# Third expert product kept by token half in one bank, with a new instruction order and more idle products, in an encoder kernel on 8 cores

## The diff under test

1. `hidden2` puts its results by token half (`bank(u, c ^ j)` for `bank(u, j)`), so that one bank holds one half of the tokens with the two experts of a pair on the two halves of the partitions. The shares, the negated biases and the weights that spread the shares (`pick`) follow the same order.
2. `expert_out` is then two matmuls over 128 rows, one per token half, into one bank, in place of four over 64 rows into two. `moe_copy` reads that bank, and VectorE's `moe` is gone.
3. The shares of images 0 and 1 arrive in four transfers with one semaphore per image, in place of two transfers and a semaphore per pair.
4. All engines' lists and BANK_USES are made anew, with the accesses that VectorE and GpSimd share kept apart. The number of `wake` calls goes from 6 to 21. (The change's own words are 24 idle products.)

```diff
             def expert_out(b, q):
...
                 u = use(b, "moe")
-                for c, rows in enumerate(HALVES):
-                    for j in range(2):
-                        out_w = w3 if j == c else other_w3
-                        mm = pe.matmul(bank(u, c)[HALVES[c ^ j], 0:HALF], out_w[rows, q, :],
-                                       scaled[rows, 2 * q + j, :], start=(c == 1 and q == 0), stop=(q == PAIRS - 1))
+                for h, tokens in enumerate(HALVES):
+                    mm = pe.matmul(bank(u)[tokens, 0:HALF], (w3, other_w3)[h][:, q, :], scaled[:, 2 * q + h, :],
+                                   start=False, stop=(q == PAIRS - 1))
                 mm.then_inc(pairs_done, 1)
...
             def hidden2(b, q):
...
                     for c in range(2):
-                        mm = pe.matmul(bank(u, j)[HALVES[c], 0:HALF], w2[rows, q, HALVES[j]], act1[rows, b % 2, q, c ^ j, :],
+                        mm = pe.matmul(bank(u, c ^ j)[HALVES[c], 0:HALF], w2[rows, q, HALVES[j]], act1[rows, b % 2, q, c ^ j, :],
...
             def moe_copy(b, p):
...
-                act.activation(moe_t[:, b % 2, cols], bank(u, 1)[:, cols], ACT.Copy).then_inc(moe_copied, 1)
+                last = p == len(FINAL_PARTS[b]) - 1
+                act.activation(moe_t[:, b % 2, cols], bank(u)[:, cols], ACT.Copy
+                               ).then_inc(read[u.bank] if last else moe_copied, 1)
...
-            def moe(b, p):
-                u = use(b, "moe")
-                dve.wait_ge(moe_copied, parts_until(FINAL_PARTS, b, p))
-                cols = slice(FINAL_PARTS[b][p].start * ROWS, FINAL_PARTS[b][p].stop * ROWS)
-                last = p == len(FINAL_PARTS[b]) - 1
-                dve.tensor_tensor(moe_t[:, b % 2, cols], bank(u)[:, cols], moe_t[:, b % 2, cols], ALU.add
-                                  ).then_inc(read[u.bank] if last else moe_added, 1)
...
             def load_shares(b):
...
-                by_pair = share_rows[SENT.index(b)].rearrange("(q j) (h n) -> q (j h) n", j=2, h=2)
-                for q in range(PAIRS):
-                    for rows, blocks in ((HALVES[0], slice(0, 4, 3)), (HALVES[1], slice(1, 3))):
-                        sp.dma_start(spread[rows, b % 2, q, :, :],
-                                     by_pair[q, blocks, :].unsqueeze(0).broadcast_to([D, 2, HALF])
-                                     ).then_inc(spread_loaded[b][q], 16)
+                by_half = share_rows[SENT.index(b)].rearrange("(q j) (h n) -> j h q n", j=2, h=2)
+                for c, rows in enumerate(HALVES):
+                    for h in range(2):
+                        sp.dma_start(spread[rows, b % 2, :, h, :],
+                                     by_half[c ^ h, h].unsqueeze(0).broadcast_to([D, PAIRS, HALF])
+                                     ).then_inc(spread_loaded[b], 16)
...
# TensorE's list, first part
-            embed(0, 0)
-            embed(0, 1)
             wake(0, 0)
             wake(0, 1)
             wake(0, 2)
             wake(0, 3)
+            wake(0, 4)
+            embed(0, 0)
+            wake(0, 5)
+            embed(0, 1)
+            wake(0, 6)
+            wake(0, 7)
+            prepare_turned(0)
+            wake(0, 8)
             embed(1, 0)
-            prepare_turned(0)
-            wake(0, 4)
-            prepare_first(0)
+            wake(0, 9)
+            prepare_score(0)
+            wake(0, 10)
             norm1_turned(0, 0)
             norm1_turned(0, 1)
-            prepare_score(0)
+            wake(0, 11)
             embed(2, 0)
             query(0)
-            prepare_expert(0)
+            wake(0, 12)
+            wake(0, 13)
+            wake(0, 14)
             scores(0, 0)
+            wake(0, 15)
             scores(0, 1)
-            embed(3, 0)
+            wake(0, 16)
             scores(0, 2)
-            norm1_turned(1, 0)
+            wake(0, 17)
             scores(0, 3)
+            wake(0, 18)
             scores(0, 4)
-            wake(0, 5)
+            wake(0, 19)
             scores(0, 5)
             scores(0, 6)
             shift(0, 0)
+            embed(3, 0)
+            scores_t(0, 0, TILED)
+            scores_t(0, 1, TILED)
+            shift(0, 1)
+            norm1_turned(1, 0)
...
```

More of the change, by code:

```diff
@@ L136 @@
[L136 to L152, removed]
@@ L202 @@
[L202 to L207, removed]
-    (3, ("shift", 0), 2, 1),
+    (0, ("wake", 0), 5, 1),
+    (0, ("wake", 1), 7, 1),
+    (0, ("wake", 2), 2, 1),
+    (0, ("wake", 3), 4, 1),
+    (0, ("wake", 4), 0, 1),
+    (0, ("embed", 0), 3, 1),
+    (0, ("wake", 5), 6, 1),
+    (0, ("embed", 1), 4, 1),
+    (0, ("wake", 6), 6, 1),
+    (0, ("wake", 7), 7, 1),
@@ new lines @@
+    (0, ("turned",), 0, 1),
+    (0, ("wake", 8), 4, 1),
+    (1, ("embed", 0), 5, 1),
+    (0, ("wake", 9), 0, 1),
+    (0, ("score_w",), 4, 1),
+    (0, ("wake", 10), 2, 1),
+    (0, ("norm1", 0), 3, 1),
+    (0, ("norm1", 1), 0, 1),
+    (0, ("wake", 11), 2, 1),
+    (2, ("embed", 0), 6, 1),
+    (0, ("query",), 4, 2),
+    (0, ("wake", 12), 1, 1),
+    (0, ("wake", 13), 7, 1),
+    (0, ("wake", 14), 2, 1),
+    (0, ("scores", 0), 2, 2),
+    (0, ("wake", 15), 0, 1),
+    (0, ("scores", 1), 0, 2),
@@ new lines @@
+    (0, ("wake", 16), 7, 1),
+    (0, ("scores", 2), 6, 2),
+    (0, ("wake", 17), 3, 1),
+    (0, ("scores", 3), 0, 2),
+    (0, ("wake", 18), 3, 1),
+    (0, ("scores", 4), 2, 2),
+    (0, ("wake", 19), 6, 1),
+    (0, ("scores", 5), 0, 2),
+    (0, ("scores", 6), 6, 2),
+    (0, ("shift", 0), 4, 1),
+    (3, ("embed", 0), 3, 1),
+    (0, ("scores_t", 0), 1, 2),
+    (0, ("scores_t", 1), 6, 2),
+    (0, ("shift", 1), 5, 1),
+    (1, ("norm1", 0), 0, 1),
+    (0, ("scores_t", 2), 2, 2),
+    (0, ("scores_t", 3), 6, 2),
@@ new lines @@
+    (0, ("first_w",), 5, 1),
+    (1, ("query",), 0, 2),
+    (0, ("wake", 20), 3, 1),
+    (0, ("scores_t", 4), 6, 2),
+    (1, ("scores", 0), 3, 2),
+    (0, ("blend",), 2, 1),
+    (1, ("scores", 1), 3, 2),
+    (0, ("scores_t", 5), 6, 2),
+    (1, ("scores", 2), 3, 2),
+    (1, ("scores", 3), 6, 2),
+    (1, ("scores", 4), 4, 2),
+    (1, ("scores", 5), 6, 2),
+    (2, ("norm1", 0), 3, 1),
+    (1, ("shift", 0), 0, 1),
+    (1, ("scores", 6), 4, 2),
+    (1, ("scores_t", 0), 6, 2),
+    (1, ("shift", 1), 1, 1),
@@ new lines @@
+    (1, ("scores_t", 1), 4, 2),
+    (1, ("scores_t", 2), 6, 2),
+    (1, ("scores_t", 3), 0, 2),
+    (2, ("query",), 4, 2),
+    (1, ("scores_t", 4), 6, 2),
+    (0, ("last_scores",), 0, 2),
+    (2, ("scores", 0), 6, 2),
+    (1, ("blend",), 0, 1),
+    (1, ("scores_t", 5), 6, 2),
+    (0, ("attn",), 1, 2),
+    (2, ("scores", 1), 6, 2),
+    (2, ("scores", 2), 2, 2),
+    (2, ("scores", 3), 2, 2),
+    (2, ("scores", 4), 6, 2),
+    (3, ("norm1", 0), 1, 1),
+    (2, ("scores", 5), 2, 2),
+    (2, ("scores", 6), 6, 2),
@@ new lines @@
+    (2, ("shift", 0), 4, 1),
+    (1, ("attn",), 1, 2),
+    (0, ("norm2",), 0, 1),
+    (2, ("shift", 1), 5, 1),
+    (2, ("scores_t", 0), 6, 2),
+    (2, ("scores_t", 1), 2, 2),
+    (2, ("scores_t", 2), 0, 2),
+    (0, ("router",), 7, 1),
+    (2, ("scores_t", 3), 4, 2),
+    (0, ("logits",), 7, 1),
+    (2, ("scores_t", 4), 0, 2),
+    (3, ("query",), 2, 2),
+    (2, ("scores_t", 5), 4, 2),
+    (2, ("blend",), 0, 1),
+    (3, ("scores", 0), 6, 2),
+    (3, ("scores", 1), 4, 2),
+    (3, ("scores", 2), 6, 2),
@@ L209 @@
+    (1, ("norm2",), 1, 1),
+    (3, ("scores", 3), 4, 2),
+    (1, ("router",), 1, 1),
+    (3, ("scores", 4), 6, 2),
+    (0, ("expert_w",), 4, 1),
+    (3, ("shift", 0), 2, 1),
+    (1, ("logits",), 5, 1),
+    (0, ("weights",), 1, 1),
+    (3, ("scores", 5), 4, 2),
+    (3, ("scores", 6), 6, 2),
+    (3, ("scores_t", 0), 4, 2),
     (3, ("shift", 1), 3, 1),
-    (1, ("logits",), 6, 1),
-    (0, ("weights",), 4, 1),
-    (3, ("scores_t", 0), 0, 2),
     (3, ("scores_t", 1), 6, 2),
     (2, ("last_scores",), 2, 2),
-    (3, ("scores_t", 2), 0, 2),
+    (3, ("scores_t", 2), 4, 2),
@@ L250 @@
-    (3, ("hidden1", 0), 6, 2),
[L251 to L258, removed]
+    (3, ("blend",), 1, 1),
+    (0, ("hidden1", 0), 4, 2),
+    (3, ("scores_t", 4), 2, 2),
+    (0, ("hidden1", 1), 6, 2),
+    (0, ("hidden2", 0), 4, 2),
+    (2, ("attn",), 2, 2),
+    (0, ("bias",), 0, 1),
+    (0, ("hidden1", 2), 4, 2),
@@ new lines @@
+    (1, ("hidden1", 0), 2, 2),
+    (0, ("hidden2", 1), 6, 2),
+    (0, ("hidden2", 2), 4, 2),
+    (3, ("scores_t", 5), 2, 2),
+    (1, ("weights",), 0, 1),
+    (0, ("moe",), 6, 1),
+    (2, ("norm2",), 3, 1),
+    (3, ("attn",), 1, 2),
+    (2, ("router",), 7, 1),
+    (2, ("logits",), 7, 1),
+    (1, ("hidden1", 1), 0, 2),
+    (1, ("hidden1", 2), 4, 2),
+    (2, ("hidden1", 0), 2, 2),
+    (2, ("hidden1", 1), 0, 2),
+    (2, ("hidden1", 2), 4, 2),
+    (1, ("hidden2", 0), 6, 2),
+    (1, ("hidden2", 1), 2, 2),
@@ new lines @@
+    (3, ("norm2",), 1, 1),
+    (1, ("moe",), 0, 1),
+    (0, ("back", 0), 4, 1),
+    (3, ("router",), 1, 1),
+    (1, ("hidden2", 2), 5, 2),
```

(174 more changed lines are left out.)

363 lines of the change are left out of this document (122 added, 241 removed).

## What the kernel has to compute

```python
h = patches8x8(x) @ W.T + b                      # 784 tokens of 64 features per image
h = concatenate([h, txt], axis=1)                # 816 tokens
n = layernorm(h)
Q, K, V = n @ Wq + bq, n @ Wk + bk, n @ Wv + bv
h = h + softmax(Q @ K.T / 8) @ V
f = layernorm(h)
logits = softmax(relu(f @ router_w1 + router_b1) @ router_w2 + router_b2)   # 6 experts
top_w, top_i = top_k(logits, 2);  share = softmax(top_w)
h1 = relu(f @ expert_w1[e] + expert_b1[e])       # for every expert e, 64 wide
h2 = relu(h1 @ expert_w2[e] + expert_b2[e])
out_e = h2 @ expert_w3[e] + expert_b3[e]
h = h + sum over the 2 chosen e of share[e] * out_e
```

## The kernel as it stood

| what | before |
|---|---|
| time, median of 2 runs | 130.85 us (128.45 and 133.25) |
| profiled execution: its time, its span on the slowest core | 128.97 us, 127.2 us |
| spans of the 8 cores | 124.7 to 127.2 us |
| TensorE busy | 113.4 us (89%), 882 instructions |
| VectorE, ScalarE, GpSimd busy | 87.7, 68.6, 52.3 us |
| third product (L1114), two groups of 48 instructions | 9.6 and 9.5 us, 509 ns each |
| value product (L969), 96 instructions | 18.9 us, 514 ns each |
| addition of the two banks (L1850), 5 instructions | 2.4 us |
| idle products (L851), 6 instructions | 2.7 us, 552 ns each |

### One profiled run, no edit

How to read it: one execution, slowest core, us unless ns; L and a number is a source line. 1 busy time by engine, 2 the same in 40 slices (tenths; PEclk the granted TensorE clock), 3 DMA queues, 4 the chain that set the end, 5 groups by cost and what they waited for, 6 DMA issues and landing times.

```text
span 127.2 us, 2562 instructions; the slowest of 8 cores (124.7 to 127.2 us)
## 1 busy us (share of the span) xinstructions
PE 113.4 (89%) x882; PEld 55.7 (44%) x882; DVE 87.7 (69%) x206; ACT 68.6 (54%) x123; POOL 52.3 (41%) x82
## 2 busy tenths in 40 slices
PE   0797888969999999899999999999899999999960
PEld 0555354434343534463334453475455474444510
DVE  0188799359721059867998861797999999864860
ACT  2123956475389755848774278344457647418110
POOL 6035585868584893936390930309231000000000
PEclk9999998599999999999999999999999999999999
DMA  3991222300002323000000000850049102000032
GB/s 94 162 291 45 59 65 57 70 0 0 3 3 63 76 48 84 0 5 0 0 0 0 0 11 28 220 146 5 6 110 263 29 0 66 0 5 0 14 97 86
DMA packets 10443, 7.03 MB, mean 55 GB/s; under 512 B 7484, under 2 KB 9545, under 8 KB 10428
## 3 DMA queue, kind: packets, MB, share of 16 engines
q1 hardware_dynamic: 10136, 6.65, 21.1%
q10 hardware_dynamic: 296, 0.23, 0.7%
HBM read 5.17 MB, written 1.71 MB: 54 GB/s over the span
## 4 chain that ended last, share of the span: by engine, by line
PE 71%; ACT 7%; DVE 5%; issue 5%; POOL 5%; DMA 4%; ACTq 1%; DVEq 0%; POOLq 0%
PE work L969 14%; PE work L955 14%; PE work L1091 7%; PE work L1079 7%; PE work L1114 7%; PE work L934 5%; DMA h<-in_text 4%; ACT x L1373 3%; PE work L1010 3%; POOL rstd L665 2%; ACT probs L1397 2%; PE work L921 2%; PE work L1102 2%; PE work L944 2%; PE work L1066 1%
## 5 line engine op out<-in xcount | busy, mean ns | idle before, releaser
L1680 DVE TENSOR_REDUCE minus_max<-work 128x1 f32<-128x816 f32 (+1 forms) x28 | 27.1, 1001 | 7.5 <-PE work L934 7.4
L1397 ACT ACTIVATE probs<-work 128x816 f32<-128x816 f32 x24 | 20.1, 850 | 11.0 <-PE work L955 10.8
L955 PE MATMUL work<-shifted,x 64*64 64x408 f32 (+1 forms) x160 | 21.4, 530 | 0.4 <-ACT probs L1397 0.3
L665 POOL TENSOR_TENSOR rstd<-var,minus_half 102x8 f32<-102x8 f32 (+1 forms) x9 | 14.1, 1572 | 15.3 <-DVE var L1652 15.2
L969 PE MATMUL work<-probs,keys 128*64 128x408 f32 x96 | 18.9, 514 | 0.0
L1840 DVE SCALAR_TENSOR_TENSOR first_rows<-work,minus_b,spread 128x408 f32<-128x408 f32 x24 | 14.0, 636 | 2.4 <-ACT spread L1455 1.7
L655 POOL TENSOR_TENSOR max_diag<-early,minus_max 128x256 fp32r<-128x256 f32 (+1 forms) x16 | 8.4, 525 | 15.6 <-DVE minus_max L1680 10.2
L934 PE MATMUL work<-x_hi,query_hi 64*128 64x408 f32 x56 | 11.7, 441 | 2.3 <-DVE minus_max L1680 1.4
L1478 ACT ACTIVATE act<-work 128x816 f32<-128x816 f32 x12 | 10.1, 850 | 5.0 <-PE work L1079 4.9
L955 PEld LDWEIGHTS work<-shifted,x 64*64 64x64 f32 (+1 forms) x160 | 7.5, 149 | 10.2 <-issue 9.6
L1091 PE MATMUL work<-act,late 64*64 64x408 f32 x96 | 10.5, 514 | 0.3 <-ACT spread L1455 0.3
(11 more groups left out here) (140 smaller groups left out, 184.9 us busy)
## 6 DMA issues: line engine op xcount, KB each, us to landing
spread<-share_rows SPq DMA_DIRECT2D x12, 204.0 KB, 4.7
key_rows<-first_rows SPq DMA_DIRECT2D x8, 102.0 KB
keys<-key_rows SPq DMA_DIRECT2D x4, 192.0 KB, 2.4
out<-h SPq DMA_DIRECT2D x3, 204.0 KB
late<-in_late SPq DMA_DIRECT2D x1, 409.5 KB, 7.3
patches<-in_patches SPq DMA_DIRECT2D x1, 392.0 KB, 6.5
out<-h SPq DMA_DIRECT2D x2, 102.0 KB
patches<-in_patches SPq DMA_DIRECT2D x2, 98.0 KB, 3.3
```

The lines of the kernel that those rows point to most:

```text
L665: pool.tensor_tensor(into, values, tokens_of(minus_half[:, :], b, k, p), ALU.pow).then_inc(rstd_ready[k][b], 1)
L955: mm = pe.matmul(bank(u, k)[m, 0:HALF], x1[rows, b % RING, t * P:(t + 1) * P][:, m], side(shifted[rows, b % 2, :], h), start=True, stop=True)
L1397: act.activation(probs[:, b % 2, t:t2 + 1, h * HALF:(h + 1) * HALF], pair(u), ACT.Exp, scale=SCALE).then_inc(read[u.bank], 1)
L1680: dve.tensor_reduce(minus_max[0:n, b, t:t + 1], pair(u)[0:n], AX.XY, ALU.max, negate=True).then_inc(read[u.bank], 1)
```

## Measured

Slower: a run takes 7.3% more time than it did.

| | before | after |
|---|---|---|
| median (lowest to highest), us | 129.75 (128.45 to 133.77), 10 executions | 137.98 (137.62 to 139.18), 13 executions |
| ratio, 95% interval | 1 | 1.0729 [1.0678, 1.0781] |
| profiled execution: time, span of the slowest core | 128.97 us, 127.2 us | 137.62 us, 135.6 us |

The kernel is slower by 7%, outside the forecast range of 124.0 to 129.3 us.

The account below looks back on a forecast made before the run. TensorE was taken to bound the kernel from 30 us on; a span of 127.2 less 0.42, 1.8 and 0.3 gave 124.7 us, plus 1.8 us between span and time, 126.5 us, range 124.0 to 129.3.

Parts of the forecast that it names:

- one term for the clock: Core 5 between 20 and 30 us: the dip to 0.83 mostly vanishes, slowest core near 125.4 us, a gain of 1.8 us.
- a gain of 0.3 us in the first 30 us: First 30 us: what the new order gains, given that added idle products also stand in front of real ones, 0.3 us.
- the named slow way: Stretch without gaps: TensorE waits some 3 us for VectorE's maxima or shares awaited whole, 132 us; slower by over 2%: 0.13.
- the idle products: Before the stretch from 20 to 30 us: fifteen more fill gaps, so the clock's dip mostly vanishes, 1.8 us gained.
- the end and the third product: At the end VectorE's last addition leaves the path, 0.42 us; the third product's new form gains TensorE nothing.

## Afterwards

### Why the prediction was right or wrong

**Main cause of the outcome.** The new order of the instructions, together with the way the shares are sent in it, made the kernel slower. With the new layout, the new third product and 21 idle products, but in the old order and with the shares sent pair by pair, the kernel took 129.79 us; in the new order, with one semaphore for an image's shares, it took 138.94 us on the same chip. The loss has two parts. The larger one is TensorE's clock: with the new order the granted clock fell to 0.81 near 82 us and stayed there. In one execution two neighbouring cores without this fall took 129.0 and 129.8 us, and six that fell took 135.0 to 135.6, so the fall is worth some 6 us. The smaller part is there at full clock too: 124.7 to 125.7 us before, 126.6 to 128.1 us in the old order with all of the new content, 128.3 to 130.4 us on the new kernel's cores without the fall. Of these some 4 us about 2 belong to the content with its idle products and about 2 to the order.

**Wrong: the clock was treated as an early affair.** This is the step that failed by most. The sum had one term for the clock, a gain of 1.8 us from filling an early dip to 0.83 between 20 and 30 us; for the rest of the kernel it counted on full clock and gave no reason. The dip did go from core 5, where it was forecast to, and the clock was then lost at the other end: 0.86 between 80 and 90 us and 0.81 from 90 us on, while TensorE was busy 10.00 of 10 us. That cost some 6 us, and nothing of it was among the ways named for a slower result.
The Trainium skill, "TensorE: Matmul & The Clock Gate", section "Seeing it yourself" in Part 1, tells of a peak-current limit that takes a whole die to 13/16 of the clock, 81.2%, and holds it there while the load lasts. This case's traces agree with the level (0.81) and with the hold to the end; they differ on the die, since cores 0 and 1 fell while cores 2 and 3 of the same die did not (mean clock 0.923 against 1.000 and 0.979), and the measurement decides.

**Wrong: the new order was put at a gain of 0.3 us in the first 30 us.** The added idle products were said to fill gaps, and what the order gains, less what they cost real products behind them, was set at 0.3 us without a row for it. On full-clock cores TensorE spent 21.0 us of its first 30 on real products before, 18.3 us in the old order with the new content and 16.9 us in the new order. Six more us of idle products closed only 1.9 us of gaps. The other 4.1 us came out of the time of real products, and the spans differ by 4.2 us (129.0 and 124.8 us). Against the old order with the same content, the new one had left TensorE idle 1.66 us longer by 80 us and spent 0.8 us more on idle products; that is the 2.4 us by which these spans differ (129.0 and 126.6 us).

**Wrong: the named slow way, TensorE waiting for maxima or for shares awaited whole, at 132 us.** On a full-clock core of the new kernel TensorE waited 0.9 us in all for maxima, and no engine waited for the transfer of the shares. The wait for shares exists elsewhere: with the new layout in the old order VectorE stood 2.4 us for the last of four transfers, and full-clock cores took 129.4 to 130.3 us. One execution on another chip, in which no core fell to 0.81, took 132.03 us; that it meets the figure of 132 us is luck.

**Right in sign, sized too high: the idle products.** With 21 of them in the old order no core of the profiled execution shows the dip any more (granted clock 1.00 between 20 and 30 us, where it had been 0.83), and executions without a pair of cores at a lower clock took 128.41 and 128.91 us. Without them the new order takes 131.2 to 133.0 us on its better cores. But they are not free: 21 take some 8 us of TensorE against 2.7 us for 6, and in the old order they alone made full-clock cores about 1 us slower, 125.4 to 127.1 us. The term was put at 1.8 us of gain for the slowest core; with all of the content in the old order the median went from 130.97 to 129.79 us, and the ratio to the better executions of the kernel before is 1.0048 [0.9997, 1.0100], so against these nothing is left. Nor is the dip gone in the new order: in each of three profiled executions one or two of the eight cores have a granted clock of 0.83 between 10 and 20 us.

**Right: the end and the third product.** VectorE's last addition left the path: from ScalarE's copy to the transposes it is 0.39 us against 0.80, so 0.41 of the 0.42 us forecast. The third product gains TensorE nothing: on full-clock cores an instruction has a mean of 517 ns in the new form and 509 ns in the old, half as many running two at a time.

**What stays open.** What in the new order brings the fall isn't settled. It isn't the third product, whose first instruction on a full-clock core comes at 93.8 us, after the fall near 82, and which the old order held without a fall. It isn't image 1's late turn: put forward, all cores fell as before and the kernel took 139.98 us. The way the shares are sent differs with the order in the deciding pair of runs; with the new kernel's transfers in the old order no core of the profiled execution fell to 0.81, but on another chip, so this rival isn't excluded. Idle products aren't enough, since the old order with 21 kept its clock; that the fall near 82 us could do without them isn't shown, since with none four cores fell to 0.81 in one execution of four, between 60 and 70 us. TensorE's being full isn't enough: the old order has 10.00 of 10 us between 70 and 80 us and stayed at 1.00, and on another chip the new kernel itself ran from 80 to 100 us at 10.00 of 10 with the clock at 1.00. The chip seems to have a part in it: in two sets of runs every execution of the new kernel fell, in a third, on another chip, three of four, on one or two pairs of cores. There, and on the chip of the run without idle products, the kernel before also has executions with a pair of cores near 0.91 in the mean, and one with a pair at 0.83. That the order decides is shown for one chip only, 4 of 4 executions against 0 of 8. A last try, three expert products moved behind a value product, can't be judged: in the execution profiled on its chip the unmoved kernel did not fall near 82 us either. Also open is why the old order with all of the new content is about 1 us slower at full clock than with the idle products alone (126.6 to 128.1 against 125.4 to 127.1 us).

### What to carry to other kernels

Compare a re-ordered kernel with the old one core by core at the same granted clock before looking for waits: here 129.0 and 135.2 us of one execution split the loss at once. Then run the new content in the old order: 129.79 against 138.94 us told order from content. Count how much idle time added idle products really close: six us more of them closed 1.9 us. And a semaphore over several transfers makes the first reader wait for the last: with one semaphore for an image's four transfers the landing had a median of 5.9 us and a last one of 7.2 us, against 4.5 and 5.9 us by pairs, and VectorE stood 2.4 us.

### What the hardware showed unexpectedly

- TensorE's granted clock can fall from 1.00 to 0.81 in full work, on pairs of cores (0 and 1 down at 0.923 in the mean, 2 and 3 at 1.000 and 0.979), and does not come back before the end. 0.81 is neither of the levels 1.2 and 2.4 GHz, but between them.
- It depends on the order of the instructions, or on the cut of the transfers that came with it: all eight cores in 4 of 4 executions at 138.94 us, none in 8 of 8 at 129.79 us on the same chip.
- It differs from one set of runs, and one chip, to another: one kernel fell near 82 us in one set of runs, and on another chip either on no core (132.03 us) or on one or two pairs (140.72 to 140.91 us), with no core near 82 us in the profile taken there.
